# A two-layer gate kernel: x loaded with D on the partitions instead of transposed on TensorE

**Profile.** The page is one execution under the profiler, slowest core; times in us unless marked ns, Lnnn a source line. Parts: engine busy times, 40 slices in busy tenths (PEclk is TensorE's granted clock), DMA queues, the critical chain, the costliest instruction groups (busy, mean ns, idle before and its releaser), DMA issues.

```text
span 795.6 us, 17574 instructions
## 1 busy us (share of the span) xinstructions
PE 756.6 (95%) x6404; PEld 750.1 (94%) x6404; DVE 449.6 (57%) x684; ACT 461.9 (58%) x678; POOL 243.7 (31%) x134
## 2 busy tenths in 40 slices
PE   2999999999999989999999999999999998999993
PEld 2999999999999989999999999999999998999993
DVE  1348533434567767777643344344346776787872
ACT  2555455465777647575755545645577755565652
POOL 2443321321333151606033304231132405060300
PEclk9999999999999999999999999999999999999997
DMA  9996966786342788989997997686653358898677
GB/s 317 278 303 207 311 210 217 224 290 231 98 133 81 246 277 292 321 299 325 396 383 261 337 358 237 203 295 222 231 182 106 107 168 260 310 316 312 219 325 310
DMA packets 153602, 202.85 MB, mean 255 GB/s; under 512 B 4496, under 2 KB 137168, under 8 KB 137168
## 3 DMA queue, kind: packets, MB, share of 16 engines
q1 hardware_dynamic: 144096, 134.95, 53.4%
q10 hardware_dynamic: 9456, 67.21, 21.3%
HBM read 135.04 MB, written 67.11 MB: 254 GB/s over the span
## 4 chain that ended last, share of the span: by engine, by line
PE 81%; DMA 12%; POOL 2%; issue 2%; DVE 1%; ACT 1%; ACTq 0%; POOLq 0%; SPq 0%
PE bank L294 28%; PE bank L308 20%; PE bank L256 18%; PE bank L267 12%; DMA raw<-L_rec_W 8%; POOL raw L231 2%; PE bank L277 2%; DMA out<-slot 2%; DMA slot<-r_x 2%; DMA h<-L_rec_be 1%; ACT spread L412 0%; ACT slot L412 0%; POOLq L53 0%; ACTq L435 0%; DVE spread L557 0%
## 5 line engine op out<-in xcount | busy, mean ns | idle before, releaser
L294 PE MATMUL bank<-turned,wt 128*128 128x128 f32 x2048 | 271.8, 276 | 0.4 <-ACT turned L394 0.4
L294 PEld LDWEIGHTS bank<-turned,wt 128*128 128x128 f32 x2048 | 259.0, 197 | 1.1 <-ACT turned L394 0.9
L399 ACT ACTIVATE wt<-bank 128x512 f32<-128x512 f32 x256 | 153.4, 602 | 180.0 <-PE bank L267 173.7
L308 PE MATMUL bank<-wt,h 128*128 128x128 f32 x2048 | 247.9, 276 | 0.0
L308 PEld LDWEIGHTS bank<-wt,h 128*128 128x128 f32 x2048 | 238.6, 193 | 1.7 <-issue 0.2
L527 DVE TENSOR_TENSOR h<-bank,h 128x512 f32<-128x512 f32 x192 | 132.9, 692 | 177.6 <-PE bank L294 177.6
L394 ACT ACTIVATE turned<-bank 128x512 f32<-128x512 f32 x256 | 152.6, 597 | 85.3 <-PE bank L256 83.4
L231 POOL TENSOR_TENSOR raw<-raw,s1t 128x1024 f32<-128x1024 f32 x64 | 121.8, 1919 | 256.3 <-DMA raw<-L_rec_W 245.3
L231 POOL TENSOR_TENSOR raw<-raw,s2t 128x1024 f32<-128x1024 f32 x64 | 121.2, 1904 | 250.0 <-DMA raw<-L_rec_W 249.9
L256 PE MATMUL bank<-ident,slot 128*128 128x128 f32 x1024 | 191.9, 310 | 0.6 <-DMA slot<-r_x 0.6
L557 DVE TENSOR_TENSOR slot<-bank,spread 128x512 f32<-128x512 f32 x224 | 154.8, 691 | 65.2 <-PE bank L308 65.0
(11 more groups left out here) (43 smaller groups left out, 27.5 us busy)
## 6 DMA issues: line engine op xcount, KB each, us to landing
slot<-r_x SPq DMA_DIRECT2D x64, 1024.0 KB, 8.1
raw<-L_rec_W SPq DMA_DIRECT2D x128, 512.0 KB, 6.8
out<-slot ACTq DMA_DIRECT2D x56, 1024.0 KB, 7.5
out<-spread ACTq DMA_DIRECT2D x8, 1024.0 KB, 6.6
spread<-L_rec_b SPq DMA_DIRECT2D x4, 32.0 KB, 6.0
spread<-L_rec_g SPq DMA_DIRECT2D x4, 32.0 KB, 5.7
spread<-L_rec_be SPq DMA_DIRECT2D x4, 32.0 KB, 5.3
spread<-L_rec_m SPq DMA_DIRECT2D x4, 32.0 KB, 4.9
```

Of the source, the lines that this page charges most:

```text
L294: mm = nc.tensor.matmul(mm_bank[g % MM_BANKS][:, c * P:(c + 1) * P], wt_c[:, g * GC + c, :], turned[g % 2][:, c, :], start=True, stop=True)
L308: mm = nc.tensor.matmul(mm_bank[g % MM_BANKS][:, c * P:(c + 1) * P], h[:, g * GC + c, t * P:(t + 1) * P], wt_c[:, g * GC + c, :], start=Tr ...
L399: nc.scalar.activation(wt[:, g * BANK:(g + 1) * BANK], banks[g % len(banks)][:, :], ACT.Copy).then_inc(prep_copied, 1)
```

**Starting point.**

| | before |
|---|---|
| median of 3 runs | 794.7 us (793.75 to 795.83) |
| span of the profiled execution | 795.6 us |
| TensorE (PE) busy | 756.6 us, 95% |
| ScalarE (ACT) busy | 461.9 us, 58% |
| VectorE (DVE) busy | 449.6 us, 57% |
| GpSimd (POOL) busy | 243.7 us, 31% |
| DMA | 153,602 packets, 202.85 MB, mean 255 GB/s |

**Computes.**

```python
h = jnp.einsum('bdc,cid->bci', x, W1) + b1[None]
h = (h - m1[None]) * (g1[None] * jax.lax.rsqrt(v1 + EPS)[None]) + be1[None]
h = jax.nn.relu(h)
y = jnp.einsum('bci,cdi->bcd', h, W2) + b2[None]
y = (y - m2[None]) * (g2[None] * jax.lax.rsqrt(v2 + EPS)[None]) + be2[None]
w = jax.nn.sigmoid(jnp.transpose(y, (0, 2, 1)))     # (512, 512, 64)
```

**Patch.** x is loaded with D on the partitions: each partition d of a slot holds 128 rows b of 64 contiguous channels, so each contiguous run in DRAM is 64 values, 256 bytes, where it was 32 x 64 values, 8 KB. The matmul of the first layer reads x from the slot directly, with a stride of 64 values. The transposes of x, their PSUM banks, the `turned` buffers and ScalarE's copies are gone. A slot is loaded anew once the products of its tile are made. The loop of loads on SyncE is written out.

```diff
@@ load_x @@
-                             x[row:row + P, bass.ds(j * P + p * n, n), :]).then_inc(x_loaded[t], 16)
+                             x[row + p * n:row + (p + 1) * n, bass.ts(j, P), :].rearrange("b d c -> d b c")
+                             ).then_inc(x_loaded[t], 16)
@@ SyncE's loop @@
-                with sp.Fori(0, LAST_J) as j:
+                for j in range(LAST_J):
                     for q in range(RAW):
                         load_lot(half, 0, j + 1, q)
-                    sp.wait_ge(turn_made, turns(half, j, 0, LAST_G))
+                    sp.wait_ge(group_made, products(half, 0, j, 0, LAST_G))
                     for p in range(PIECES):
                         load_x(half, j + 1, 0, p)
                         load_lot(half, 0, j + 1, RAW + p)
-                    sp.wait_ge(turn_made, turns(half, j, LAST_T, LAST_G))
+                    sp.wait_ge(group_made, products(half, 0, j, LAST_T, LAST_G))
                     for p in range(PIECES):
                         load_x(half, j + 1, LAST_T, p)
@@ TensorE @@
-            def turn(half, j, t, g):
-                if g == 0:
-                    tiles = 16 * PIECES * (CHUNKS * half + 1)
-                    pe.wait_ge(x_loaded[t], (16 * PIECES) * j + tiles)
-                for c in range(GC):
-                    tr = nc.tensor.transpose(turn_bank[g % 2][:, c * P:(c + 1) * P],
-                                             x_tile(half, t)[:, :, g * GC + c], ident[:, :])
-                tr.then_inc(turn_made, 1)
...
-            def squeeze_tile(half, j, t, turn_next, between):
+            def squeeze_tile(half, j, t, between):
+                tiles = 16 * PIECES * (CHUNKS * half + 1)
+                pe.wait_ge(x_loaded[t], (16 * PIECES) * j + tiles)
                 for g in range(GROUPS):
-                    if g < LAST_G:
-                        turn(half, j, t, g + 1)
-                    else:
-                        turn_next()
-                    pe.wait_ge(turn_copied, turns(half, j, t, g))
                     if t == 0:
                         pe.wait_ge(prep_copied, items(half, 0, j, g))
                     pe.wait_ge(group_taken, products(half, 0, j, t, g))
                     for c in range(GC):
                         mm = nc.tensor.matmul(mm_bank[g % MM_BANKS][:, c * P:(c + 1) * P],
-                                              wt_c[:, g * GC + c, :], turned[g % 2][:, c, :],
+                                              wt_c[:, g * GC + c, :], x_tile(half, t)[:, :, g * GC + c],
                                               start=True, stop=True)
                     mm.then_inc(group_made, 1)
                     between(g)
@@ ScalarE @@
-            def copy_turned(half, j, t, g):
-                act.wait_ge(turn_made, turns(half, j, t, g))
-                nc.scalar.activation(turned[g % 2][:, :, :].rearrange("p c b -> p (c b)"),
-                                     turn_bank[g % 2][:, :], ACT.Copy).then_inc(turn_copied, 1)
```

More of the change, by code:

```diff
@@ L65, in squeeze_expand_gate_kernel @@
         slots = [sb(f"slot{s}", [P, P, C]) for s in range(TILES)]
-        turned = [sb(f"turned{s}", [P, GC, P]) for s in range(2)]
         raw = [sb(f"raw{s}", [P, LOT * GC, P]) for s in range(RAW)]
@@ L87, in squeeze_expand_gate_kernel @@
         mm_bank = psum[0:MM_BANKS]
-        turn_bank = psum[4:6]
         prep_bank1, spread_bank1 = [psum[6]], [psum[7]]
@@ L107, in squeeze_expand_gate_kernel @@
         raw_scaled = sem("raw_scaled")
-        turn_made = sem("turn_made")
-        turn_copied = sem("turn_copied")
         prep_made = sem("prep_made")
@@ L135, in products @@
             return (TILES * GROUPS) * j + (N_PHASE * (2 * half + phase) + t * GROUPS + g + 1)
-        def turns(half, j, t, g):
-            return (TILES * GROUPS) * j + (N_PHASE * half + t * GROUPS + g + 1)
         def items(half, phase, j, g):
@@ L201, in _ @@
                         load_lot(half, 0, j + 1, RAW + p)
-                    sp.wait_ge(turn_made, turns(half, j, LAST_T, LAST_G))
+                    sp.wait_ge(group_made, products(half, 0, j, LAST_T, LAST_G))
                     for p in range(PIECES):
                         load_x(half, j + 1, LAST_T, p)
-                with sp.Fori(0, CHUNKS) as k:
+                for k in range(CHUNKS):
                     for q in range(LOTS):
@@ L326, in squeeze_chunk @@
                 def squeeze_chunk(j, rest_of_first):
-                    squeeze_tile(half, j, 0, lambda: turn(half, j, LAST_T, 0), rest_of_first)
-                    squeeze_tile(half, j, LAST_T, lambda: turn(half, j + 1, 0, 0),
-                                 lambda g: prep(half, 0, j + 1, g, prep_bank1))
+                    squeeze_tile(half, j, 0, rest_of_first)
+                    squeeze_tile(half, j, LAST_T, lambda g: prep(half, 0, j + 1, g, prep_bank1))
                 def rest_of_first(g):
@@ L333, in rest_of_first @@
                         prep(half, 0, 0, g + AHEAD, prep_bank0)
-                if half == 0:
-                    turn(half, 0, 0, 0)
                 squeeze_chunk(0, rest_of_first)
@@ L347, in _ @@
                     tr.then_inc(bn_turned, 1)
-                squeeze_tile(half, LAST_J, 0, lambda: turn(half, LAST_J, LAST_T, 0), nothing)
+                squeeze_tile(half, LAST_J, 0, nothing)
                 def first_of_phase2(g):
@@ L355, in first_of_phase2 @@
                     spread_shifts(half, 0, g, spread_bank1)
-                squeeze_tile(half, LAST_J, LAST_T, nothing, first_of_phase2)
+                squeeze_tile(half, LAST_J, LAST_T, first_of_phase2)
                 with pe.Fori(0, LAST_J) as k:
@@ L371, in first_of_next_half @@
                         prep(half + 1, 0, 0, g, prep_bank2)
[L372 to L376, removed]
                 expand_tile(half, LAST_J, LAST_T, first_of_next_half)
@@ L412, in sigmoid, with squeeze_tile @@
                 nc.scalar.activation(part, part, ACT.Sigmoid).then_inc(sigm_done, 1)
-            def turned_tile(half, j, t, turned_next, between):
+            def squeeze_tile(between):
                 for g in range(GROUPS):
[L416 to L419, removed]
                     between(g)
@@ L457, in _, with squeeze_chunk @@
             for half in range(HALVES):
-                def turned_chunk(j, rest_of_first, first=False):
-                    turned_tile(half, j, 0, lambda: copy_turned(half, j, LAST_T, 0), rest_of_first)
+                def squeeze_chunk(j, rest_of_first, first=False):
+                    squeeze_tile(rest_of_first)
                     def next_of_phase1(g):
@@ L468, in next_of_phase1 @@
                             store(half - 1, LAST_J, LAST_T, (g - LAST_G) // 2 + PIECES - 1)
-                    turned_tile(half, j, LAST_T, lambda: copy_turned(half, j + 1, 0, 0), next_of_phase1)
+                    squeeze_tile(next_of_phase1)
                 def rest_of_first(g):
@@ L473, in rest_of_first @@
                         copy_prep(half, 0, 0, g + AHEAD, prep_bank0)
-                if half == 0:
-                    copy_turned(half, 0, 0, 0)
-                turned_chunk(0, rest_of_first, first=True)
+                squeeze_chunk(0, rest_of_first, first=True)
                 with act.Fori(1, LAST_J) as j:
-                    turned_chunk(j, nothing)
+                    squeeze_chunk(j, nothing)
                 def relus(t, g):
@@ L490, in first_of_phase2 @@
                     relus(LAST_T, g)
-                turned_tile(half, LAST_J, 0, lambda: copy_turned(half, LAST_J, LAST_T, 0), lambda g: relus(0, g))
-                turned_tile(half, LAST_J, LAST_T, nothing, first_of_phase2)
+                squeeze_tile(lambda g: relus(0, g))
+                squeeze_tile(first_of_phase2)
                 def next_of_phase2(g):
@@ L501, in first_of_next_half @@
                         copy_prep(half + 1, 0, 0, g, prep_bank2)
-                    if half < HALVES - 1 and g == LAST_G:
-                        copy_turned(half + 1, 0, 0, 0)
                 with act.Fori(0, LAST_J) as k:
@@ L544, in output_tile @@
                 if type(k) is int and k == 0:
-                    dve.wait_ge(turn_made, turns(half, LAST_J, t, LAST_G))
+                    dve.wait_ge(group_made, products(half, 0, LAST_J, t, LAST_G))
                 elif type(k) is int and k == LAST_J and t == LAST_T:
```

**Effect.** Change in run time: +13.7%.

The changed kernel takes 905.7 us (median of 3 runs, 901.9 to 906.3), the one before 794.7 us: a ratio of 1.1375, 95% interval 1.1339 to 1.1410. That is 111 us slower, near the 900 us forecast. What the profile shows behind that number is not what the forecast described.

What follows compares the result with a forecast made beforehand. The prediction took the loads of x in 256-byte runs to pace the first layers' chunks, no longer TensorE. Stretches growing by 56 and 37 us plus 12 at the turn bring 795 to 900 us, range 825 to 1015.

Steps and rivals of the forecast that it cites:

- That removing the transposes would relieve TensorE: First-layer stretches: removing x's transposes takes about 145 us of the chain of waits; by TensorE alone the kernel ends near 650 us.
- That the loads in runs of 256 bytes pace the chunks: First layers: each of four chunks waits for its loads, 65 us plus some 4 us; stretches grow by 56 and 37 us.
- The cost of a run: Loads of x: one 256-byte run takes 24 ns, so x needs 197 us of all 16 engines in each half.
- The line: Loads of x: estimate through about 331 ns per 8 KB run and 31 ns per 512 bytes, giving 21 ns for 256 bytes.
- the addition for short runs: Loads of x: 24 ns taken for 256 bytes instead of 21, as such a run might cost as much as 512 bytes, 31.
- the forecast's own 4 us of latency: First-layer chunks: some 4 us added to 65 us of loads, since a slot is reloaded only once its tile is multiplied.
- the sum: Whole kernel: 795 + 56 + 37 + 12 = 900 us, from the two first-layer stretches and the turn between the halves.
- the other side: Loads of x: a 256-byte run costs 15.6 ns, half of 512 bytes; kernel near 764 us; chance of faster 0.10.
- ScalarE's copies of the transposed x: ScalarE: loses copies of 152.6 us, but it was waiting for TensorE anyway.
- the second layers: Second layer's stretches in both halves: they stay as they were.
- the turn between the halves: Between the halves: x waits for the stores and then takes about 12 us longer than before.

**Why the prediction came out near, and which of its steps failed.**

The change cost 111 us for two reasons that overlap in time, and the forecast of 900 us named only one of them. The one that it did not name ends last in every middle chunk and is the main cause: the products read x with a stride of 256 bytes, and a group of four takes 1.75 us where it took 0.89. The one that it named, the loads of x in runs of 256 bytes, would by itself cost as much (73 us, against 69 for the stride alone), but runs beside the first.

- **That removing the transposes would relieve TensorE: failed.** The forecast subtracted the 145 us that the transposes of x held in the chain of waits and had TensorE end near 650 us. It took for granted that the product keeps its price when it reads x from the loaded slot, where the 128 values lie 64 values, 256 bytes, apart. A group of four products took 0.89 us from the contiguous copy and takes 1.75 us from the slot. Transpose and product together had taken 1.48, so over 256 groups TensorE gained 69 us of work rather than losing any, and a chunk went from 54.4 to 63.1 us of TensorE alone (16 groups at 1.48 and 16 at 1.92 before; 16 at 1.75 and 16 at 2.19 after). With the old loads of 8 KB put back and only the strided read kept, the kernel took 864.3 us, 69 more than before, with the DMA engines at 0.59. In the changed kernel's middle chunks TensorE is busy 63.1 of 63.1 us, and its strided products hold 43.7% of the chain of waits. A sign of it stood in the trace of before: a group of four transposes of x, which read the slot with that stride, took 0.58 us from start to start, a group of the weights' transposes, which read contiguous values, 0.44.
- **What kind of stride costs.** One kernel read x in the products with seven strides in turn. With strides of 1 and 2 values (4 and 8 bytes) the group took 0.89 and 0.92 us, from 4 values (16 bytes) to 64 it took 1.75 to 1.86. The Trainium skill, page "SBUF — State Buffer", section "Specifications (TRN2)", says that SBUF has 16-byte cachelines and that at least two hits in a line are needed for full bandwidth; by that rule, the step between strides of 8 and 16 bytes agrees.
- **That the loads in runs of 256 bytes pace the chunks: not what ended last, though nearly.** With the short runs kept and the products reading contiguous values, the kernel took 867.7 us, at 61 us a chunk, TensorE busy for 42.5 to 46 of them. The kernel before with the short runs alone, its transposes kept, took 874.4 us. So the short runs alone cost 73 to 81 us. In the changed kernel they are 2 us a chunk short of setting the pace. What they add to the slow products is 41 us (905.7 us, against 864.3 with the strided read alone): at the starts of the two halves TensorE waits for x, and for weights that come late as well.
- **The cost of a run: 24 ns forecast, 19 to 20 measured.** The forecast took 24 ns, between the 21 of a line through the costs of 8 KB and 512 bytes and the 31 of a run of 512 bytes. The load queue took 53.4% of 16 engines in 795.6 us before, 6,798 us, and 65.2% in 900.0 us after, 9,389 us. With x at 331 ns for each of 8,192 long runs before, as estimated from the stores, x takes 9,389 - 6,798 + 2,711 = 5,302 us after, 20.2 ns for each of 262,144 runs. Worked out the same way, it is 19.7 ns with the contiguous read and 19.0 in the kernel before with short runs. The line was the better guide; the addition for short runs was not there. With 20.2 ns and the forecast's own 4 us of latency a chunk comes to 61.4 us, and 61.0 was measured. The Trainium skill, page "DMA: Bandwidth & Descriptors", section "Specifications", puts the least size for line rate at 512 bytes. The trace agrees in part: 256 bytes in 20.2 ns are 12.7 GB/s for an engine, but 512 bytes in 31 ns are 16.5, not the 24.7 of runs of 8 KB.
- **Why the sum was near: luck.** With the short runs as the only brake the kernel took 868 us where the forecast, which was a forecast of just that, said 900: 32 us too many, as it had 4 ns a run too much and a pace of 69 us instead of 61. The strided products, which it did not have, add 38 us to these 868 and set the pace at 63. Two errors of opposite sign nearly cancelled. They did so in each stretch too: the first layer of the first half was forecast at 303 us and took 306, that of the second at 262 and 12 more at the turn, and took 273. The range of 825 to 1,015 us held the time, but for a reason that the forecast did not contain.
- **A slip in the sum of the other side.** For a run of 15.6 ns the forecast had the two first layers shrink by 12 and 22 us. By its own form the second is 28 + 3 x 52 + 27 = 211 instead of 225, so 14. The runs of 256 bytes cost 19 to 20 ns, so that case did not arise, and nothing else hangs on the slip.
- **What was right besides:** ScalarE's copies of the transposed x were not a limit (TensorE had waited 0.4 us for them in all; ScalarE's busy time fell from 461.9 to 316.6 us), the second layers stayed as they were, and the turn between the halves costs more (14 us, by comparison with the changed kernel with its old loads of 8 KB; 12 forecast). The late first tiles at the very start, 24 us by the same comparison, are covered in the forecast only as one more chunk at the loads' pace.

With neither the strided read nor the short runs (a kernel that multiplies other values than it should), the time was 709.1 us, 86 us less than before: that is what the removal of the transposes would be worth, and not 145, as the loads then set a pace of about 40 us a chunk where TensorE has 36 us of work. Either brake alone adds 155 to 159 us to it, both together 197. So mending one of them would return about 40 us only.

**What to carry to other kernels.**

A copy between a load and a matmul may be there for its layout as well as for the transpose: before it is taken out, look at how far apart the values lie in the operand that the matmul will read instead, and price the matmul anew. When a change meets two limits that run side by side, make the run with each one alone and the run with neither; a single run with one of them removed (here minus 38 or minus 41 us) makes either look smaller than the 69 to 81 us that it costs alone. A forecast that lands on the time is not yet an explanation: here the duration of one group of products, 0.89 us before and 1.75 after, was in the profile to tell that it was not.

**What the runs showed of the hardware beyond that.**

- x in runs of 256 bytes is counted as packets of 1 KB: q1 has 201,440 packets, less 144,096 of before plus their 8,192 for x are 65,536, for 67.1 MB. Four runs share a packet, about 81 ns, where a weight packet of 512 bytes took about 31 (both worked out from the queues' shares).
- fp32 weights read with a stride of 256 bytes are slow as well, 310 ns against 196 for one load, so making x the weight operand brings a product group only from 1.75 to 1.65 us.
- Strides of 4 and 8 values are slightly slower than longer ones (1.79 and 1.86 against 1.75 us for a group). No run here tells why.
- Where TensorE waited for the loads, with contiguous reads and short runs, it was busy 42.5 and 46 of 61 us and the granted clock was 0.83 and 0.80 in those stretches, between its levels of 1.2 and 2.4 GHz; with the strided read it was busy without a gap and the clock was 0.98 to 1.00. What that costs is not separated here: a product's record went from 276 to 303 ns on average, and a load of x starts only when the tile before it in its slot is multiplied.
